# Queries and keys projected feature-major, their stacks assembled by DMA through a scratch tensor, and units run batch by batch on one slot schedule

## The edit

The columns of the weights are reordered so that 128 features of the first halves (both heads' keys, then both heads' queries) and 128 of the second halves come out with features on partitions; a projection of queries and keys is then 2 by 6 matmuls over 512 tokens, twice a unit, and the values are projected apart, 48 matmuls of 128 columns. The rotation takes [128, 2, 512] at a time: two products on VectorE, the sum on GpSimd in place, the high part on ScalarE and the low part on VectorE. The pack transposes, the key copies and the stack copies are gone: high and low parts are stored to a DRAM tensor `qk_rows` by two DMAs, and five DMAs load them into `stack` and `aug`, for each half of a unit. All engines walk through one list of slots, in which a unit's steps have places relative to its first score, from -31 to 31. The last values of a unit move into slots of the next one. Units go through batch 0 and then batch 1; the rows of batch 1 are normalised within the loop, and the weights are loaded pair by pair.

```diff
-MAX_AT = {5: (0, 1), 7: (2, 3), 9: (4, 5), 11: (6, 7), 13: (8, 9), 14: (10, 11), 15: (12, 13), 16: (14, 15),
-          17: (16, 17), 18: (18, 19), 19: (20, 21), 20: (22, 23)}
-MAX_ROWS_AT = 21
-
+
+QK_AT = (-31, -27)
+ROPE_AT = (-29, -25)
+SUM_AT = (-28, -24)
+HIGH_AT = (-27, -23)
+LOW_AT = (-26, -22)
+V_AT = (-20, -16)
+MAX_AT = {-20: (0, 1), -19: (2, 3), -18: (4, 5), -17: (6,), -16: (7,), -15: (8, 9), -14: (10, 11), -13: (12, 13),
+          -12: (14, 15), -11: (16, 17), -10: (18,), -9: (19, 20), -8: (21,), -7: (22, 23)}
+NEGATE_AT, ROWS_AT = -6, -5
...
+             21: (1, (0, 1, 2, 3)), 23: (1, (4,)), 24: (1, (5,)), 25: (1, (6,)), 26: (1, (7,))}
+NORMAL_AT = {7: (0, 0), 17: (0, 1), 22: (1, 0), 27: (1, 1)}
+CONTEXT_AT = {24: 0, 28: 1}
+OUTPUT_AT = {26: 0, 27: 1, 30: 2, 31: 3}
...
+X_AT = {SLOTS * (i // 2) + (10, 14)[i % 2]: BT + i for i in range(BT)}
+W_AT = {SLOTS * u + QK_AT[0] - 6: u for u in range(1, NP_)}
...
-        halves = sb("halves", [P, 2, HALVES], F16)
-        stack = sb("stack", [P, B, 4, S], F16)
-        aug = sb("aug", [65, B, 4, S], F16)
-        v = sb("v", [P, 2, B, BT, 2, D + 1], F16)
...
+        rope_a = sb("rope_a", [P, 2, 512], F32)
+        rope_b = sb("rope_b", [P, 2, 512], F32)
+        maskf = rope_a[:, 0, 0:2 * P].rearrange("p (m c) -> p m c", m=2)
+        high = sb("high", [P, 2, 2, 512], F16)
+        low = sb("low", [P, 2, 2, 512], F16)
+        stack = sb("stack", [P, 2, 4, S], F16)
+        aug = sb("aug", [65, 2, 4, S], F16)
+        v = sb("v", [P, 2, 2, BT, 2, D + 1], F16)
...
+            def load_pair(u):
+                if u >= 1:
+                    sp.wait_ge(w_low_ready, u)
+                sp.dma_start(w32[:, :, :].rearrange("p k c -> p (k c)"), wqkv[:, u]).then_inc(w_arrived, 16)
+
+            def store_rows(n, c):
+                half = slice(512 * c, 512 * (c + 1))
+                for a, tile, ready in ((0, high, high_ready), (1, low, low_ready)):
+                    sp.wait_ge(ready, 2 * n + c + 1)
+                    sp.dma_start(qk_rows[n % 2, a, :, :, :, half].rearrange("b r f t -> (b r) f t"),
+                                 tile[:, c]).then_inc(rows_stored[c], 16)
+
+            def load_stacks(n, c):
+                half = slice(512 * c, 512 * (c + 1))
+
+                def rows(a, b0, b1):
+                    return qk_rows[n % 2, a, b0:b1, :, :, half].rearrange("b r f t -> (r f) b t")
+
+                sp.wait_ge(rows_stored[c], 32 * (n + 1))
+                if n >= 2:
+                    sp.wait_ge(st_ready, SLOTS * (n - 1))
+                sp.dma_start(stack[0:D, n % 2, :, half], rows(0, 0, 4)).then_inc(stack_in[c], 16)
+                sp.dma_start(stack[D:2 * D, n % 2, 0:2, half], rows(0, 0, 2)).then_inc(stack_in[c], 16)
+                sp.dma_start(stack[D:2 * D, n % 2, 2:4, half], rows(1, 2, 4)).then_inc(stack_in[c], 16)
+                sp.dma_start(aug[0:D, n % 2, 0:2, half], rows(0, 2, 4)).then_inc(stack_in[c], 16)
+                sp.dma_start(aug[0:D, n % 2, 2:4, half], rows(1, 0, 2)).then_inc(stack_in[c], 16)
...
+                if n == -1:
+                    sp.dma_start(wo_sb[:, :, :].rearrange("p u n -> p (u n)"), wo).then_inc(s_wo, 16)
+                if n + 2 < NU:
+                    store_rows(n + 2, 0)
+                if 0 <= n + 1 < NU:
+                    max_row(n + 1)
+                if n + 2 < NU:
+                    store_rows(n + 2, 1)
+                    load_stacks(n + 2, 0)
+                    load_stacks(n + 2, 1)
+                if n + 3 < NP_:
+                    load_pair(n + 3)
...
+            def rope_sum(n, c):
+                pool.wait_ge(rope_terms, 4 * n + 2 * c + 2)
+                nc.gpsimd.tensor_tensor(rope_a[:], rope_a[:], rope_b[:], ALU.add).then_inc(roped_ready, 1)
+
...
+            def high_half(n, c):
+                act.wait_ge(roped_ready, 2 * n + c + 1)
+                if n > 0:
+                    act.wait_ge(rows_stored[c], 32 * n)
+                nc.scalar.activation(high[:, c], rope_a[:], ACT.Copy).then_inc(high_ready, 1)
...
-                        mm = nc.tensor.matmul(qkv_ps[t % 2][:, 0:384], xT[:, a, kc, tok:tok + P],
-                                              w16[:, c, kc, bass.ds(p, 1), :].rearrange("p o c -> p (o c)"),
-                                              start=(kc == 0 and a == 0 and c == 0), stop=(kc == KC - 1 and a == 1))
-                mm.then_inc(qkv_ready, 1)
...
-                for hh in range(2):
-                    k, q = K_AT[hh], Q_AT[hh]
-                    nc.tensor.transpose(tp16[:, hh * P:(hh + 1) * P], halves[:, i, k:k + 2 * D], ident16[:])
-                    nc.tensor.transpose(tp16[:, (2 + hh) * P:(3 + hh) * P], halves[:, i, q:q + 2 * D], ident16[:])
-                    mm = nc.tensor.transpose(tp16[:, (4 + hh) * P:(5 + hh) * P],
-                                             halves[:, i, k + 2 * D:k + 4 * D], ident16[:])
-                mm.then_inc(pack_tp, 1)
-
-            def max_piece(n, b, i):
-
+                    for a, d in ((0, 0), (0, 1), (1, 0)):
+                        mm = nc.tensor.matmul(feed_ps[:, f, :], w16[:, d, kc, u, P * f:P * (f + 1)],
+                                              xT[:, a, kc, tok:tok + 512],
+                                              start=(kc == 0 and a == 0 and d == 0), stop=(kc == KC - 1 and a == 1))
+                if f == 1:
+                    mm.then_inc(qk_ready, 1)
+
+            def project_values(n, c):
+                b, u = divmod(n, NP_)
+                feed_turn(("v", n, c))
+                for i in range(4):
+                    tok = S * b + 512 * c + P * i
+                    for kc in range(KC):
+                        for a, d in ((0, 0), (0, 1), (1, 0)):
+                            mm = nc.tensor.matmul(feed_ps[:, 0, i * P:(i + 1) * P], xT[:, a, kc, tok:tok + P],
+                                                  w16[:, d, kc, u, 2 * P:3 * P],
+                                                  start=(kc == 0 and a == 0 and d == 0), stop=(kc == KC - 1 and a == 1))
+                mm.then_inc(v_ready, 1)
...
+            def max_piece(n, i):
                 qt, hh, hf, w = MPIECES[i]
...
-                pe.wait_ge(tp_free, before_pack(n, qt) + 1)
+                use = SIDE["max", n, i]
+                if use >= 2:
+                    pe.wait_ge(side_free, use - 1)
+                if i == 0:
+                    pe.wait_ge(stack_in[0], 80 * (n + 1))
+                if qt == 4 and hh == 0 and hf == 0:
+                    pe.wait_ge(stack_in[1], 80 * (n + 1))
                 diag = qt // 4 == hf
-                ps = side_ps[bank]
-                mm = nc.tensor.matmul(ps[:, 0:w], stack[:, b, 2 + hh, qt * P:(qt + 1) * P],
-                                      stack[:, b, hh, 512 * hf:512 * hf + w], start=True, stop=not diag)
+                ps = side_ps[use % 2]
+                mm = nc.tensor.matmul(ps[:, 0:w], stack[:, n % 2, 2 + hh, qt * P:(qt + 1) * P],
+                                      stack[:, n % 2, hh, 512 * hf:512 * hf + w], start=True, stop=not diag)
...
+            def rope_products(n, c):
+                half = slice(512 * c, 512 * (c + 1))
+                if n + c > 0:
+                    dve.wait_ge(low_ready, 2 * n + c)
+                dve.wait_ge(qk_ready, 2 * n + c + 1)
+                nc.vector.tensor_tensor(rope_a[:], feed_ps[:, :, :], rc[:, half].unsqueeze(1).to_broadcast([P, 2, 512]),
                                         ALU.mult).then_inc(rope_terms, 1)
...
+                nc.vector.tensor_tensor(rope_b[:], feed_ps[:, ::-1, :], rs[:, :, half], ALU.mult).then_inc(rope_terms, 1)
+
+            def low_half(n, c):
+                dve.wait_ge(high_ready, 2 * n + c + 1)
+                nc.vector.tensor_tensor(low[:, c], rope_a[:], high[:, c], ALU.subtract).then_inc(low_ready, 1)
...
+            for g in range(FIRST_SLOT, END_SLOT):
+                if g == 0:
+                    pe.wait_ge(s_setup, 4)
+                if 0 <= g < SLOTS * NU:
+                    scores(g // SLOTS, g % SLOTS)
+                for n, pieces in events(g, MAX_AT):
+                    max_piece(n, pieces[0])
+                for c in range(2):
+                    for f in range(2):
+                        if unit_at(g - f, QK_AT[c]) is not None:
+                            project(unit_at(g - f, QK_AT[c]), c, f)
+                    if unit_at(g, V_AT[c]) is not None:
+                        project_values(unit_at(g, V_AT[c]), c)
+                if g - 2 in X_AT:
+                    feed_turn(("x", X_AT[g - 2], 0))
+                    x_transpose(X_AT[g - 2], feed_ps[:, 1, :])
+                for n, half in events(g, CONTEXT_AT):
+                    context(n, half)
+                for n, j in events(g, OUTPUT_AT):
+                    output(n, j)
+                for n, what in events(g, VALUES_AT):
+                    values(n, *what)
```

(269 more changed lines are left out.)

364 lines of the change are left out of this document (107 added, 257 removed).

## The program it belongs to

```python
qkv = jnp.einsum('bsh,hf->bsf', x, wqkv).reshape(b, s, 3, H, D)
q, k, v = (qkv[:, :, 0], qkv[:, :, 1], qkv[:, :, 2])
q = rope_alternate(q, pos)      # halves: first*cos - second*sin, second*cos + first*sin
k = rope_alternate(k, pos)
q = q / jnp.sqrt(jnp.float32(D)).astype(q.dtype)
logits = jnp.einsum('bqhd,bkhd->bhqk', q, k)
probs = jax.nn.softmax(logits + causal, axis=-1)
ctx = jnp.einsum('bhqk,bkhd->bqhd', probs, v).reshape(b, s, H * D)
return jnp.einsum('bsf,fh->bsh', ctx, wo)
```

## The kernel as it stood

| | |
|---|---|
| median of 3 runs | 1177.97 us (1175.42 to 1179.4) |
| profiled execution | 1176.47 us, span 1174.7 us |
| TensorE busy | 889.3 us (76%) |
| VectorE busy | 828.0 us (70%) |
| ScalarE busy | 678.8 us (58%) |
| GpSimd busy | 577.6 us (49%) |

### One profiled run, no edit

One profiled execution on the slowest core, in us unless ns is written; L12 is line 12 of the kernel. 1 busy time (PEld: TensorE's weight loads), 2 busy tenths in 40 slices (PEclk: granted clock), 3 DMA queues, 4 the chain that ended last, 5 costly groups with the idle time before them and its releaser, 6 DMA issues. The chain is left out here.

```text
span 1174.7 us, 26584 instructions
## 1 busy us (share of the span) xinstructions
PE 889.3 (76%) x9298; PEld 626.7 (53%) x9299; DVE 828.0 (70%) x1868; ACT 678.8 (58%) x1638; POOL 577.6 (49%) x644
## 2 busy tenths in 40 slices
PE   1657888888888888888888888863007999999980
PEld 1325555555555555555555555553005777777760
DVE  6778789789789789789789789476732444444434
ACT  3647767767777778768668668747322232323320
POOL 6416666666666656656666666747670111111110
PEclk9859999999999999999999999975558999999995
DMA  5215000000000000000000000215741111111106
GB/s 195 92 51 126 2 2 1 3 1 2 2 2 2 2 2 1 2 2 2 2 2 2 1 2 1 100 35 167 258 177 32 45 40 40 42 38 45 36 28 219
DMA packets 30804, 53.00 MB, mean 45 GB/s; under 512 B 3600, under 2 KB 25360, under 8 KB 30192
## 3 DMA queue, kind: packets, MB, share of 16 engines
q1 hardware_dynamic: 24416, 38.14, 10.2%
q0 software_dynamic: 4176, 11.43, 2.7%
q10 hardware_dynamic: 2112, 2.10, 0.5%
HBM read 35.03 MB, written 16.55 MB: 44 GB/s over the span
## 5 line engine op out<-in xcount | busy, mean ns | idle before, releaser
L348 POOL TENSOR_TENSOR probs<-p,probs 128x512 f16<-128x512 f32 (+3 forms) x384 | 348.6, 928 | 63.8 <-ACT probs L433 63.4
L432 ACT ACTIVATE p<-bank 128x512 f32<-128x512 f32 (+3 forms) x384 | 187.6, 489 | 57.3 <-PE bank L554 47.4
L714 DVE TENSOR_REDUCE mx<-bank 128x1 f32<-128x512 f32 (+3 forms) x384 | 201.3, 546 | 13.3 <-PE bank L535 10.4
L356 POOL TENSOR_TENSOR roped<-rope_a,rope_b 128x256 f32<-128x256 f32 x128 | 93.1, 727 | 221.9 <-DVE rope_b L681 221.9
L433 ACT ACTIVATE probs<-bank 128x512 f16<-128x512 f32 (+3 forms) x384 | 189.4, 493 | 0.0
L502 PE MATMUL bank<-w_in,xT 128*128 128x384 f16 x768 | 152.6, 337 | 1.9 <-DVE v L706 1.2
L532 PE MATMUL bank<-stack 128*128 128x512 f16 (+3 forms) x384 | 126.4, 338 | 33.7 <-DVE mx L714 31.2
L1163 POOL DMA_INDIRECT choice_y<-y_sb,store_index x39 | 37.4, 959 | 229.2 <-DVE y_sb L1239 229.2
L549 PE MATMUL bank<-stack 128*128 128x512 f16 (+3 forms) x384 | 126.1, 328 | 6.9 <-DMA aug<-mT 3.3
L570 PE MATMUL bank<-v,probs 128*128 128x65 f16 x3456 | 126.9, 194 | 4.7 <-POOL probs L348 4.7
L551 PE MATMUL bank<-aug 65*128 65x512 f16 (+3 forms) x384 | 126.2, 331 | 0.0
(11 more groups left out here) (150 smaller groups left out, 1809.3 us busy)
## 6 DMA issues: line engine op xcount, KB each, us to landing
w_in<-gate SPq DMA_DIRECT2D x8, 704.0 KB, 5.1
w_in<-up SPq DMA_DIRECT2D x8, 704.0 KB, 5.1
w_in<-down SPq DMA_DIRECT2D x8, 640.0 KB, 6.0
slot_x<-zeros SPq DMA_DIRECT2D x1, 5011.5 KB, 21.4
x_in<-slot_x SPq DMA_DIRECT2D x39, 128.5 KB, 2.1
y_choices<-choice_y SPq DMA_DIRECT2D x8, 512.0 KB, 7.0
probs<-wqkv SPq DMA_DIRECT2D x1, 3072.0 KB, 10.9
out<-h ACTq DMA_DIRECT2D x4, 512.0 KB, 3.9
```

Of the source, the lines that this page charges most:

```text
L348: nc.gpsimd.tensor_tensor(p16[1][:, s // NPC, c:c + w], p32[:, s % RING, 0:w], p16[0][:, s // NPC, c:c + w], ALU.subtract).then_inc(plo_do ...
L356: nc.gpsimd.tensor_tensor(roped[:, t % 2], rope_a[:, t % 2], rope_b[:, t % 2], ALU.add).then_inc(roped_ready, 1)
L432: nc.scalar.activation(p32[:, s % RING, 0:w], st_ps[s % 2][:, 0:w], ACT.Exp)
L714: nc.vector.reduce_max(mx[:, hf, 8 * hh + qt:8 * hh + qt + 1], side_ps[bank][:, 0:w], AX.X).then_inc(side_free, 1)
```

## A guess before measuring

TensorE was taken to set the attention loop's pace: 44.4 us a unit falling to 39.3, 5 us over 16 units saving 80; with 15 saved at the start, 1178 - 80 - 15 = 1083 us; predicted 1080, between 1030 and 1132.

## On the chip

New time over old: 1.096, so slower.

The change made the kernel slower: 1290.57 us median (1287.2 to 1294.74, 4 runs) against 1177.89 us, a ratio of 1.096 (95% interval 1.0935 to 1.0984). The forecast was 1080 us. The profiled execution took 1294.74 us, its span is 1293.0 us.

What follows compares the result with a forecast made beforehand.

Steps and rivals of the forecast that it cites:

- the round trip through DRAM: In each unit, a store and five loads take 6 to 8 us; TensorE should stand 1 to 3 us there.
- The slack: Between the second half's last low part and the unit's first maximum: two slots, about 3 us.
- The rival that the prediction named: Round trip holds every unit's maxima some 8 us beyond the slack: 46 us a unit, about 1195 us; slower 0.06.
- Taking the packs away: In the attention loop, removing the pack transposes saves TensorE 3.1 us of waiting and 3 us of work a unit.
- The start: Before the loop: waits for half of the tokens and one pair's weights, but gains the round trip; 15 us saved.
- The unit before the change: In the attention loop, nine units in 400 us: about 44.4 us each, TensorE working 37.4 and standing 7.0.
- the maxima's wait on VectorE: In the attention loop, about half of this wait of 1.9 us a unit should go.

## Looking back

### Why the prediction was wrong

**The main cause.** The kernel became slower by 113 us because of the order of the transfers on SyncE's queue. Two transfers that TensorE was about to need stood behind stores that were not ready: the row of maxima behind the store of the first half's low part, and the loads of the first half's stacks behind the stores of the second half. With only these two orders changed (below: with the orders put right), every transfer and instruction kept, the kernel took 1147.5 us, 143 us less than the changed kernel and 2.5% less than the kernel before. The loads alone moved up gave 1172.3 us, the row alone 1264.9 us.

**The step that failed.** The prediction put the price of the round trip through DRAM at 1 to 3 us of TensorE waiting in a unit, 2 us in its sum: a store and five loads of 6 to 8 us after the second half's low part, less about 3 us, two slots, in which TensorE still has other work. The term was too small, and two costs beside it were left out.

- The slack was not there. From the end of the second half's low part to the first maximum it took 6.7 to 7.3 us in every unit from the third on, as forecast, and the transfers were as fast as thought (2.5 us a store, 3.5 to 3.7 a load). But TensorE came to that maximum only 0.5 to 1.7 us after the low part, not 3, and stood 5.1 to 6.7 us each time; in a stretch of 400 us the wait is 45.5 us, 5.8 us a unit. The prediction's own figures did not give its term either: 6 to 8 less 3 is 3 to 5 us, and with 4 its sum would have been 41.3 us a unit and 1113 us, still faster than before. Nor did the first maximum need the path that was priced: it reads the stacks of the first half alone, whose low part is ready some 10 us earlier. Only their place in the queue tied these loads to the second half's stores, and the prediction did not walk through the queue.
- The row of maxima had no term. Its DMA was in the kernel before too, where TensorE waited 3.3 us for it in the whole span; the change put new stores ahead of it, and the scores then waited 2.2 us a unit for it (17.2 us in 400).
- The clock had no term. Within each of the two waits of the unit that was looked at, the granted clock fell to the lower level, and TensorE did the next 4 to 5 us of work at or near half speed (granted 0.54 and 0.50). Over the loop the clock was 0.87; TensorE was busy 38.4 us a unit (302.19 of 400), against 34.8 at 0.97 with the orders put right and 36.8 at 1.00 before the change. Over the last eleven steps 9.9 us of a unit's busy time lie at the lower level, 2.2 with the orders put right and none before the change. So 3.6 of the 9.5 us by which the orders lengthen a unit are busy time at the lower clock, and 5.9 are idle.

**The rival that the prediction named** was near to this: the round trip holds the maxima by 8 us more than the slack, with nothing behind them in TensorE's order, 46 us a unit and about 1195 us. Its wait was the one that came, at 5.8 us a unit, but 46 us was too short, because the wait for the row and the clock were missing from it; and slower than before had a chance of only 0.06. The length of the round trip by itself was not the cause: with the orders put right and the loads left out after the second unit the kernel took 1142.4 us, 5 us less than with the loads in.

**What was right, and how much it was worth.** Taking the packs away does relieve TensorE: 36.8 us busy a unit before, 34.8 with the orders put right. Part of this 34.8 is the clock: with busy time weighted by the clock granted at each moment, the last eleven steps have 33.4 us a unit with the orders put right and 36.7 before, so the work fell by 3.3 us, where 3 were forecast. The start does become shorter: with the orders put right the first row of maxima is at 66.3 us where it was at 80.3, 14 us where 15 were forecast (7.8 us in the kernel as changed, whose first score then waited for the row to 83.1 us, against 83.7 before).

**What would have been wrong even with the orders put right.** The forecast was 39.3 us a unit and 1083 us; with the orders put right it is 41.3 and 1147.5. Three things account for most of it.

- The unit before the change was taken for 44.4 us, from a count of nine in 400 us. The transposes of the rows of maxima, one a unit, give 43.7, so some 11 of the 80 us forecast for 16 units were not there to be saved.
- The start's gain is given back. The rows of batch 1 that the start no longer normalises are normalised in the first four units, which took 45.8 us each instead of 41.3. With this work left out the kernel took 1131.0 us, so it costs 16.6 us, more than the 14 us that were saved.
- TensorE's other waits did not shrink. By the forecast TensorE's idle time falls from 7.0 us a unit to about 5; it fell from 6.9 to 6.5. The forecast had the maxima's wait on VectorE halved, from 1.9 us a unit; it is 2.3 with the orders put right (21.8 us in 400), though VectorE is busy 276.78 us instead of 338.21. And a new wait of 2.0 us a unit stands before the value matmuls: VectorE's normalisation behind the low half, which waits for ScalarE, which waits for GpSimd. Removing that wait alone, by letting VectorE normalise first, gave 1150.6 us, no gain: waits of other matmuls took its place. What it would take to turn these into time was not tried.

### What to carry to other kernels

When a change adds transfers, write down the issuing engine's list in order with the wait of each, and ask of every transfer that the bottleneck needs what stands ahead of it; a transfer that is ready in time can still leave late, here by 7 and by 9 us. A wait of TensorE should be priced with the lower clock behind it, which here added some 60% to the idle time (3.6 us to 5.9). And work put off from the start into a full loop is not saved: 14 us gained at the start cost 16.6 in the loop.

The Trainium skill, "Perfetto Trace Analysis", section "DMA Optimizations", suggests, above all for loops and control flow, that it may help to give one DMA-capable engine the inputs and another the outputs. Here stores held up loads on one engine's queue by some 9 us in a unit; no run shows what a second issuing engine would have done, as the order alone removed the wait.

### What the runs showed of the hardware that was not expected

- The low half on VectorE (128x1024, two operands in SBUF) took 1.22 us at its shortest and 1.95 us when it came into a series of GpSimd subtractions (500.61 us, with GpSimd busy from 499.44 to 503.47); with both orders changed its mean was 1.93 us from 300 to 700 us. From the third unit of the kernel after on, those of 1.94 and 1.95 us began just after a GpSimd subtraction of 0.91 us had begun, and those of 1.22 and 1.23 us as one was ending. The Trainium skill, "SBUF — State Buffer", section "SBUF: two separate sides", says that VectorE with two SBUF inputs and a GpSimd instruction that reads SBUF take turns at a shared pair of ports, and that the later one waits for the whole instruction of the other. The 0.73 us of difference agree with that; no run took GpSimd away to show it.
- Idle time that the profile files under "issue" was a wait for another engine: 30.3 us before the value matmuls over the span, 0.1 us once VectorE's normalisation was moved ahead of its rotation steps.
